# Two halves for the end of an output projection, and another order in the layer norm behind it

## The diff under test

The 32 accumulations get an order of their own, `WO`: quarters 0 and 1 as before, then quarters 2 and 3 for the first four slots, then quarters 2 and 3 for the other four. `ENDS` holds each slot's last accumulation: 20 to 23 and 28 to 31, where it was 24 to 31. `h2` becomes two tiles, one for each half of the slots, and three weight tiles move in memory. ScalarE's layer norm is cut into `rstd_of` and `norm_lo`; for each accumulation n ScalarE now does the copy of the slot that ended at n - 2, then the norm of the slot that ended at n - 1, then the reciprocal deviation of the slot that ended at n. VectorE goes by the same distances.

```diff
 WS = [4, 5, 6, 7, 0, 1, 2, 3]
+WO = [(q, u) for qs, us in (((0,), range(8)), ((1,), range(8)), ((2, 3), range(4)), ((2, 3), range(4, 8)))
+      for q in qs for u in us]
+WO_NO = {a: n for n, a in enumerate(WO)}
+ENDS = [WO_NO[3, u] for u in range(8)]
 
 
 GU = ([("g", 0, 1), ("u", 0, 1), ("g", 1, 1), ("u", 1, 1), ("g", 0, 0), ("u", 0, 0), ("g", 1, 0), ("u", 1, 0)]
...
     "pb": (Z0 + 86016, [128, 2560], BF16),
     "pt0": (Z0 + 91136, [128, 1024], BF16),
     "pt1": (Z0 + 93184, [128, 1024], BF16),
-    "h2": (H0, [128, NC, 1024], BF16),
+    "h2_1": (H0, [128, NC, 512], BF16),
+    "h2_0": (H0 + 16384, [128, NC, 512], BF16),
     "hid0": (H0 + 32768, [128, 32, 1024], BF16),
     "hid1": (Z0 + 16384, [128, 32, 1024], BF16),
     "wo0": (H0 + 98304, [128, NH, 512], BF16),
-    "wo1": (H0, [128, NH, 512], BF16),
-    "wo2": (H0 + 16384, [128, NH, 512], BF16),
-    "wo3": (H0 + 32768, [128, NH, 512], BF16),
+    "wo1": (H0 + 16384, [128, NH, 512], BF16),
+    "wo2": (H0 + 32768, [128, NH, 512], BF16),
+    "wo3": (H0 + 49152, [128, NH, 512], BF16),
     "wg0": (H0 + 98304, [128, NC, 128], BF16),
     "wg1": (H0 + 102400, [128, NC, 128], BF16),
     "wu0": (H0 + 106496, [128, NC, 128], BF16),
...
         xt = [sb[f"x{i}"] for i in range(4)]
         hn = [sb[f"hn{i}"] for i in range(3)]
         h2n = [sb["h2n0"], sb["h2n1"]]
+        h2 = [sb["h2_0"], sb["h2_1"]]
         wo = [sb[f"wo{i}"] for i in range(4)]
         xres = [sb[f"xres{i}"] for i in range(8)]
         xa = [sb[f"xa{i}"] for i in range(8)]
...
 
             def wo_part(n, lo, hi):
 
-                q, s = n // 8, WS[n % 8]
+                q, u = WO[n]
+                s = WS[u]
                 bank = WORING[n % 6]
                 for h in range(lo, hi):
-                    if n % 8 == 0 and h % 4 == 0:
+                    if n == WO_NO[q, 0] and h % 4 == 0:
                         pe.wait_ge(wo_landed[4 * q + h // 4], 16)
                     if h == 0 and n >= 6:
                         pe.wait_ge(x2_added, n - 5)
...
             for n in range(9, 32):
                 for _ in wo_part(n, 0, 16):
                     pass
-                if n >= 26:
-                    u = n - 26
+                if n - 2 in ENDS:
+                    u = ENDS.index(n - 2)
                     if u > 0:
                         pe.wait_ge(h_lo, NT + u)
                         pe.wait_ge(h_hi, NT + u)
...
                     pe.wait_ge(h_lo, NT + u)
                     pe.wait_ge(h_hi, NT + u)
                     row_transposes(NT + u, h2n[u % 2], TR2)
+                if n < 3:
+                    pe.wait_ge(x2_added, 28 + 2 * n)
                 if n == 0:
-                    pe.wait_ge(x2_added, 32)
                     pe.wait_ge(h_lo, NT + 4)
                     pe.wait_ge(h_hi, NT + 4)
                 if n in (3, 4):
...
                     w = wu[par]
                 for c in range(NC):
                     m = pe.matmul(GUBK[kind, par, half], w[:, c, :],
-                                  sb["h2"][:, c, half * 512:(half + 1) * 512],
+                                  h2[half][:, c, :],
                                   start=(c == 0), stop=(c == NC - 1))
                 m.then_inc(gu_done, 1)
 
...
                                       AOP.mult).then_inc(p_ready, 1)
 
             def add_x2(n):
-                u, q = n % 8, n // 8
+                q, u = WO[n]
                 dve.wait_ge(wo_done, n + 1)
                 dve.wait_ge(xres_landed[n % 8], 16 * (n // 8 + 1))
                 dst = xa[u][:, 512 * q:512 * (q + 1)]
...
                         for s, off in ROUNDS[k // 2]:
                             max_of(h, s, off)
 
-            for n in range(4, 24):
-                add_x2(n)
-            for u in range(12):
-                if 3 <= u < 11:
-                    dve.wait_ge(tr_done, 2 * (NT + u - 3) + 2)
-                    dve.tensor_copy(sb["h2"][:, 8:16, WS[u - 3] * 128:(WS[u - 3] + 1) * 128],
+            for n in range(4, 34):
+                if n < 32:
+                    add_x2(n)
+                if n in ENDS:
+                    aggregate(NT + ENDS.index(n))
+                if n - 1 in ENDS:
+                    u = ENDS.index(n - 1)
+                    if u >= 2:
+                        dve.wait_ge(tr_done, 2 * (NT + u - 2) + 2)
+                    norm_hi(NT + u, xa[u], h2n[u % 2])
+                if n - 2 in ENDS:
+                    u = ENDS.index(n - 2)
+                    s = WS[u]
+                    dve.wait_ge(tr_done, 2 * (NT + u) + 2)
+                    dve.tensor_copy(h2[s // 4][:, 8:16, s % 4 * 128:(s % 4 + 1) * 128],
                                     TR2[1]).then_inc(h_hi, 1)
-                if u < 8:
-                    add_x2(24 + u)
-                    aggregate(NT + u)
-                if 1 <= u < 9:
-                    if u >= 3:
-                        dve.wait_ge(tr_done, 2 * (NT + u - 3) + 2)
-                    norm_hi(NT + u - 1, xa[u - 1], h2n[(u - 1) % 2])
 
             for gi, (hc, half) in enumerate(G_NO):
                 dve.wait_ge(gu_done, GU_NO[("u", hc, half)] + 1)
...
 
 
         def scalar(act):
-            def rstd_and_norm(n, src, dst):
+            def rstd_of(n):
                 act.wait_ge(mv_ready, n + 1)
                 act.activation(col(C_LN + n % 8), col(C_MV + 2 * (n % 8) + 1), AF.Ln, bias=col(C_EPS),
                                scale=1.0).then_inc(log_ready, 1)
                 act.wait_ge(log_ready, n + 1)
                 act.activation(col(C_RSTD + n % 8), col(C_LN + n % 8), AF.Exp,
                                scale=-0.5).then_inc(rstd_ready, 1)
+
+            def norm_lo(n, src, dst):
                 act.wait_ge(nb_ready, n + 1)
                 act.wait_ge(rstd_ready, n + 1)
                 act.activation(dst[:, 0:1024], src[:, 0:1024], AF.Identity, bias=col(C_NB + n % 8),
...
             def x_norm(t):
                 if t >= 3:
                     act.wait_ge(tr_done, 2 * (t - 3) + 1)
-                rstd_and_norm(t, xt[t % 4], hn[t % 3])
+                rstd_of(t)
+                norm_lo(t, xt[t % 4], hn[t % 3])
 
             def copy_fill(n):
                 kind, i, part = FILLS[n]
...
                                            accum_out=col(C_SUM + s)).then_inc(exp_done, 1)
             copy_o(NH - 1, 0)
 
-            for u in range(12):
-                if 3 <= u < 11:
-                    act.wait_ge(tr_done, 2 * (NT + u - 3) + 1)
-                    act.copy(sb["h2"][:, 0:8, WS[u - 3] * 128:(WS[u - 3] + 1) * 128],
-                             TR2[0]).then_inc(h_lo, 1)
-                if u < 8:
+            for n in range(34):
+                if n - 2 in ENDS:
+                    u = ENDS.index(n - 2)
+                    s = WS[u]
+                    act.wait_ge(tr_done, 2 * (NT + u) + 1)
+                    act.copy(h2[s // 4][:, 0:8, s % 4 * 128:(s % 4 + 1) * 128], TR2[0]).then_inc(h_lo, 1)
+                if n - 1 in ENDS:
+                    u = ENDS.index(n - 1)
                     if u >= 2:
                         act.wait_ge(tr_done, 2 * (NT + u - 2) + 1)
-                    rstd_and_norm(NT + u, xa[u], h2n[u % 2])
+                    norm_lo(NT + u, xa[u], h2n[u % 2])
+                if n in ENDS:
+                    rstd_of(NT + ENDS.index(n))
 
             for gi, (hc, half) in enumerate(G_NO):
                 act.wait_ge(gu_done, GU_NO[("g", hc, half)] + 1)
...
                              in_=x_d[t * 128:(t + 1) * 128, :]).then_inc(x_landed[t % 4], 16)
             sp.wait_ge(fill_done, len(FILLS))
             for n in range(32):
-                own = 2 * (7 - WS[n % 8])
+                q, u = WO[n]
+                own = 2 * (7 - WS[u])
                 if n >= 8:
                     sp.wait_ge(x2_added, n - 7)
                 sp.dma_start(out=xres[n % 8][:, :],
-                             in_=x_d[own * 128:(own + 1) * 128, 512 * (n // 8):512 * (n // 8 + 1)]
+                             in_=x_d[own * 128:(own + 1) * 128, 512 * q:512 * (q + 1)]
                              ).then_inc(xres_landed[n % 8], 16)
             for u in range(8):
-                sp.wait_ge(x2_added, 24 + u + 1)
+                sp.wait_ge(x2_added, ENDS[u] + 1)
                 sp.dma_start(out=x2s[WS[u] * 128:(WS[u] + 1) * 128, :],
                              in_=xa[u][:, :]).then_inc(x2_stored, 16)
             sp.wait_ge(x2_stored, 16 * 8)
```

## The computation

```python
x = x + attn(layernorm(x), wq, wk, wv, wo)      # attn ends with: return out @ wo.T
x = x + ffn(layernorm(x), w_gate, w_up, w_down)
# x: (4, 2048, 2048); 16 heads of 128; hidden size 8192
def ffn(x, w_gate, w_up, w_down):
    gate = einsum('bsd,hd->bsh', x, w_gate)
    up = einsum('bsd,hd->bsh', x, w_up)
    return einsum('bsh,dh->bsd', silu(gate) * up, w_down)
```

## Where the time went without the edit

| what | value |
|---|---|
| time, median of 3 runs | 2300.79 us (2300.5 to 2531.55) |
| the profiled execution's own time | 2302.42 us |
| its span, slowest core | 2300.4 us |
| TensorE busy (matmul) | 2225.0 us, 97% |
| VectorE, ScalarE busy | 640.2 us, 403.5 us |
| mean granted TensorE clock | 0.993 |
| granted clock, 900 to 910 us | 1.00 |
| granted clock, 920 to 930, 930 to 940, 940 to 950, 950 to 960, 960 to 970 us | 0.84, 0.68, 0.83, 0.83, 0.68 |
| granted clock, 980 to 990 us | 1.00 |

### Profiler output for the unedited kernel

How to read it: one execution, slowest core, us unless ns; L and a number is a source line. 1 busy time by engine, 2 the same in 40 slices (tenths; PEclk the granted TensorE clock), 3 DMA queues, 4 the chain that set the end, 5 groups by cost and what they waited for, 6 DMA issues and landing times.

```text
span 2300.4 us, 31102 instructions; the slowest of 8 cores (2295.9 to 2300.4 us)
## 1 busy us (share of the span) xinstructions
PE 2225.0 (97%) x12480; PEld 1163.2 (51%) x12480; DVE 640.2 (28%) x1065; ACT 403.5 (18%) x666; POOL 114.5 (5%) x220
## 2 busy tenths in 40 slices
PE   3899999999999999699999999999999999999999
PEld 2556757667575754344444444444444444444444
DVE  4735555555555654211010001010001000000000
ACT  2533333333333411210000000000000000000000
POOL 0000000000000010000000000000000000000000
PEclk9999999999999999799999999999999999999999
DMA  9442121221201296144444444444444554746462
GB/s 229 139 74 37 20 47 29 37 38 20 47 10 19 38 176 191 74 75 81 74 75 81 74 75 81 74 74 80 75 75 81 87 108 75 159 70 153 88 132 74
DMA packets 48811, 186.66 MB, mean 81 GB/s; under 512 B 5536, under 2 KB 5664, under 8 KB 40480
## 3 DMA queue, kind: packets, MB, share of 16 engines
q0 software_dynamic: 31104, 134.23, 34.6%
q1 hardware_dynamic: 17280, 50.34, 6.7%
q10 hardware_dynamic: 288, 0.10, 0.0%
HBM read 302.09 MB, written 16.78 MB: 139 GB/s over the span
## 4 chain that ended last, share of the span: by engine, by line
PE 94%; DMA 3%; DVE 2%; issue 1%; ACT 1%; DVEq 0%; SPq 0%; ACTq 0%
PE psS L495 19%; PE psF L495 10%; PE psF L323 9%; PE psS L514 9%; PE psF L310 9%; PE psO L495 5%; PE psT L495 5%; PE psF L335 5%; PE psF L514 5%; PE psS L356 3%; PE psT L402 3%; PE psO L421 3%; PE psS L386 3%; PE psO L514 2%; PE psT L514 2%; DMA x<-xkv 2%
## 5 line engine op out<-in xcount | busy, mean ns | idle before, releaser
L323 PE MATMUL psF<-h,wk 128*128 128x512 bf16 x1024 | 236.9, 382 | 5.6 <-DVE v L604 4.3
L310 PE MATMUL psF<-wv,h 128*128 128x256 bf16 x2048 | 238.6, 274 | 0.1
L495 PE MATMUL psS<-h,wg 128*128 128x512 bf16 x1024 | 228.5, 381 | 0.0
L495 PE MATMUL psS<-h,wu 128*128 128x512 bf16 x1024 | 226.4, 379 | 0.0
L495 PE MATMUL psF<-h,wg 128*128 128x512 bf16 x1024 | 226.4, 379 | 0.0
L514 PE MATMUL psS<-wd,hid 128*128 128x512 bf16 x1024 | 226.2, 379 | 0.0
L310 PEld LDWEIGHTS psF<-wv,h 128*128 128x128 bf16 x2048 | 200.2, 99 | 30.0 <-issue 0.2
L563 DVE TENSOR_REDUCE stats<-psS 128x1 f32<-128x2048 f32 (+7 forms) x128 | 173.8, 1358 | 13.6 <-DVE psS L560 0.5
L616 DVE COPY pt<-psT 128x1024 bf16<-128x1024 bf16 (+1 forms) x160 | 102.0, 638 | 224.0 <-PE psT L402 223.7
L495 PEld LDWEIGHTS psS<-h,wg 128*128 128x128 bf16 x1024 | 100.9, 99 | 122.0 <-issue 2.8
L514 PEld LDWEIGHTS psS<-wd,hid 128*128 128x128 bf16 x1024 | 100.1, 98 | 120.9
(11 more groups left out here) (74 smaller groups left out, 1736.2 us busy)
## 6 DMA issues: line engine op xcount, KB each, us to landing
wg<-wg_t POOLq DMA_DIRECT2D x64, 512.0 KB, 5.2
wu<-wu_t POOLq DMA_DIRECT2D x64, 512.0 KB, 5.2
wd<-wd_t POOLq DMA_DIRECT2D x32, 1024.0 KB, 8.3
x<-xkv SPq DMA_DIRECT2D x16, 1024.0 KB, 9.2
wv<-wv_t POOLq DMA_DIRECT2D x8, 1024.0 KB, 8.3
wk<-wk_t POOLq DMA_DIRECT2D x16, 512.0 KB, 5.4
wq<-wq_t POOLq DMA_DIRECT2D x16, 512.0 KB, 5.3
wo<-wo_t POOLq DMA_DIRECT2D x16, 512.0 KB, 26.7
```

The costliest lines, as they stand in the source:

```text
L310: m = pe.matmul(bank[:, 256 * e:256 * (e + 1)], h1[:, c, part, e, :], wv[i % 2][:, c, :], start=(c == 0), stop=(c == NC - 1))
L323: m = pe.matmul(bank, wk[i % 2][:, c, :], h1[:, c, 2 * part:2 * part + 2, :, :], start=(c == 0), stop=(c == NC - 1))
L495: m = pe.matmul(GUBK[kind, par, half], w[:, c, :], sb["h2"][:, c, half * 512:(half + 1) * 512], start=(c == 0), stop=(c == NC - 1))
```

## Expected

A serial loop through three engines was taken to bound the stretch: 66.9 us less 31.3 us of TensorE work and 0.5 us of remaining wait saves 35.1 us, giving 2266 us, range 2263 to 2274.

## Timing with the edit

Change in run time: -1.6%.

| what | before | after |
|---|---|---|
| time, median | 2301.32 us (4 runs, 2300.5 to 2531.55) | 2266.12 us (4 runs, 2265.4 to 2373.15) |
| ratio of the fast runs, 95% interval | | 0.9839 (0.9802 to 0.9876) |
| profiled execution's own time | 2302.42 us | 2265.4 us |
| its span, slowest core | 2300.4 us | 2263.5 us |
| mean granted TensorE clock | 0.993 | 0.998 |

By the medians the kernel became 35.2 us faster, 1.5%.

The account below looks back on a forecast made before the run.

Parts of the forecast that it names:

- The cause: Row transposes to third gate/up product: ScalarE's copy stands behind a norm awaiting VectorE's bias; copying first saves 35.1 us.
- One index in the forecast: In ScalarE's old order, the copy of slot u-1's transposes was said to stand behind the norm of slot u.
- idle: TensorE, between the first row transposes and the third gate/up product: five idles of 4.87 us, which go.
- work at a lowered clock: TensorE in the same stretch: granted clock 0.68 to 0.84 after the first idles; with the idles, 35.6 us.
- 0.23 us of wait: TensorE: only the first transposes of each of the two groups keep this wait.
- The slack: New order: norm ends about 3.5 us after an accumulation, next transposes come 4.3 us after it; fits by 0.8 us.
- The rival: Last quarter's weights, needed 14 us earlier, or residual loads land late; TensorE idles, clock falls: 2305 us; chance of slower 0.01.

## Review

### Why the prediction was right

**The cause.** The forecast was 2266 us and the time is 2266.12 us, and the cause is the one it named: in the kernel before, ScalarE's copy of a slot's transposes stood in its queue behind the norm of a later slot, and that norm waited for VectorE's bias, which comes after the addition of the accumulation that TensorE had just ended. Before five of the eight pairs of transposes TensorE so stood idle for 4.87 us. (The first pair needs no such copy, and the last two have no further addition to wait for.) ScalarE's new order (copy first, then the norm, then the next reciprocal deviation) is the main cause of the gain, and all of it: put alone into the kernel before, it gave 2265.05 us, against 2299.16 to 2301.59 us without it. That the forecast agrees to a tenth of a microsecond is luck, since the three undisturbed executions of the kernel after lie between 2265.4 and 2266.54 us.

One index in the forecast is wrong without harm. It put the copy of slot u - 1 behind the norm of slot u; in the program it stands behind the norm of slot u + 1. In the trace before, the norms of the first three slots start at 908.76, 912.21 and 917.02 us, and only then, at 918.17 us, the first slot's copy. That later norm is the one that needs the accumulation just before the waiting transposes, so the conclusion holds.

The Trainium skill, in "PSUM — Partial Sum Buffer", section "Engine vs sequencer instructions", says that the queues of ScalarE and VectorE are strictly first in, first out. The traces agree: the copy that TensorE waited for began only as the norm ahead of it ended (the norm ran from 951.25 us for 1.24 us, the copy began at 952.40 us), and with the two exchanged the wait of 4.87 us went to none.

**The halves.** Reordering the accumulations takes up most of the change, but the time doesn't rest on it. With the accumulations in their old order and the rest of the change kept, the kernel took 2264.9 and 2265.49 us. With the halves and ScalarE's old pairing it took about 2286 us, and TensorE idled again before exactly the three pairs of transposes whose copy stands behind a norm that needs the accumulation just issued. The forecast reckoned the gain from the new ScalarE order and counted nothing for the halves; it didn't say outright that they are worth nothing.

**The size.** The forecast took 35 us from two parts: idle, 5 x 4.87 = 24.4 us, and work at a lowered clock, the 11 us that remained. The second was right too: with the idles filled by useless matmuls the granted clock stayed at 1.00 and the time fell to 2289.45 and 2290.88 us, some 10 us, though the loop was as long as before. So about 10 of the 35 us were the price of the clock, and it was the idling that lowered it, neither the transposes nor this stage as such. The other 25 us, from there down to 2265 us, are the idle itself. The forecast left 0.23 us of wait at the first transposes of each group of four slots; they measured 0.24 and 0.30 us.

**The slack.** The forecast had the norm end 3.5 us after an accumulation and the next transposes come after 4.3 us, so that it fits by 0.8 us. It does fit, but by less. In the trace after, the second slot's norm ends 1.04 us before its transposes start (898.48 and 899.52 us), the third slot's only 0.57 us before (903.29 and 903.86 us). The forecast counted the 3.5 us from the end of the accumulation's row, which runs about 0.17 us past the start of the work behind it, and the 4.3 us from that start. In the run with ScalarE's order alone the least slack is 0.29 us (a norm ends at 920.67 us, its transposes start at 920.96 us), so this step came nearer to failing than the forecast says.

**The rival.** The forecast's way to the other side was that weights and residuals land too late, now that the last quarter's weights are needed 14 us earlier; that would have given 2305 us. They didn't bind: VectorE waits 17.3 us in sum for residual loads in both traces, the six banks that the accumulations rotate through cover it, and TensorE shows no wait for weights.

**A rival in reading such a gap.** The Trainium skill, in "Perfetto Trace Analysis", section "Identifying Performance Opportunities", says that a gap repeating on the engine that should be busy can mean too little SBUF or PSUM. Here the transposes do have only one pair of PSUM banks, and TensorE waited for their copies; yet the gap went with no bank added, by the order of one engine's queue. So the banks were enough. Whether a second pair would have closed the gap with the old order, no run shows.

### What to carry to other kernels

When an engine waits by the same amount again and again for an instruction that takes 1 us, look at what stands ahead of that instruction in its own queue, and follow that one's inputs: if they come from the engine that waits, the loop is serial whatever the engines' busy shares say (ScalarE was busy for 18% of the span). Put what frees a resource ahead of what waits for new data, and work out from the rows whether the loop then fits into the period, counting both from the same event (here it fits into 4.35 us with 0.57 us to spare). A change that does two things should be run with each alone: here one of them carried everything, and the other can't even stand without it across its groups.

### What the runs showed of the hardware

The granted clock answered to a single idle, and fast. In the run with the halves and ScalarE's old pairing, one idle of 4.87 us after a long busy stretch was enough for the transposes behind it to take 1.01 us instead of 0.61 us. The clock was 0.66 in the ten microseconds from 900 us on, a mixture of its two levels (1.2 and 2.4 GHz), 0.83 in the next ten, which hold a second idle, and 1.00 from 920 to 930 us. It didn't always fall at once: after that second idle, of 4.42 us, the first transposes still took 0.61 us, and the accumulation behind them took 5.22 us instead of 3.62 us. In the run with the idles filled, five waits of 0.55 us with TensorE busy between them left it at 1.00.

The Trainium skill, in "TensorE: Matmul & The Clock Gate", section "What's actually happening", gives those two levels and no others in between, and says that idling lowers the clock. The traces agree: in the kernel before, where the clock was low, the weights of successive matmuls were loaded 0.43 us apart (935.08, 935.50 and 935.93 us), twice the 0.216 us of a matmul at the full clock (3.45 us for 16), and the mean of this stage is 1.00 wherever TensorE is kept busy and lower only where idles lie.

The price of the clock was high: 10 us on 24.4 us of idle, so that an idle of TensorE cost 1.4 times its own length here.
